# One transpose and its split moved ahead: z tile 1 before the third v/o chunk's second pair

### Which function is being tuned?

```python
h = tok(x)                                   # embedding, conv, two softmax extensions: 512 x 512
zin = layernorm(h)
z = (zin - mean(zin)) / sqrt(var(zin) + eps) * gamma + beta
q, k, v = z @ Wq, z @ Wk, z @ Wv
attn = softmax(causal(q @ k.T / sqrt(512)))
h2 = h + (attn @ v) @ Wo + zin
y = layernorm(h2)
out = h2 + dequant(int8(y) @ int8(W_ffn).T) + ffn_bias
```

### Which lines change?

On TensorE, the transpose of z tile 1 goes ahead of the third chunk of the `vo` product's second pair instead of behind it. On VectorE, the two parts of transposed tile 1 are formed directly after the low parts of `vo` tiles 0 and 1, ahead of those of tiles 2 and 3; the normalising of tile 3 moves behind the low part of `vo` tile 3. ScalarE's and GpSimd's lists stay as they are, and no operation is added or taken away.

```diff
@@ TensorE
             vo_chunk(1, 0)
             z_t(0)
             vo_chunk(1, 1)
+            z_t(1)
             vo_chunk(1, 2)
-            z_t(1)
             z_t(2)
             vo_chunk(1, 3)
             v_tile(0)
@@ VectorE
             zt_parts(0)
             vo_lo_part(0)
             vo_lo_part(1)
-            normalise(3)
+            zt_parts(1)
             vo_lo_part(2)
             vo_lo_part(3)
-            zt_parts(1)
+            normalise(3)
             zt_parts(2)
             ffn_weight_max()
             v_lo_part(0)
```

### What did one profiled run look like?

One profiled execution on the slowest core, in us unless ns is written; L12 is line 12 of the kernel. 1 busy time (PEld: TensorE's weight loads), 2 busy tenths in 40 slices (PEclk: granted clock), 3 DMA queues, 4 the chain that ended last, 5 costly groups with the idle time before them and its releaser, 6 DMA issues.

```text
span 91.7 us, 1317 instructions; the slowest of 8 cores (88.0 to 91.7 us)
## 1 busy us (share of the span) xinstructions
PE 81.2 (89%) x452; PEld 65.1 (71%) x452; DVE 63.0 (69%) x119; ACT 43.2 (47%) x93; POOL 51.0 (56%) x75
## 2 busy tenths in 40 slices
PE   5939995996999999999799999999999999998720
PEld 5926783673686778887589988979998876764400
DVE  0151684646559958969999839977468728789870
ACT  4022142616988943797225222034238568558300
POOL 5018864920599987878920260009991900858860
PEclk9996699999999999999999999999999999999995
DMA  1995811398989600000000000000000000030036
GB/s 14 253 215 158 336 54 29 136 282 257 309 255 281 197 5 0 4 4 4 0 7 0 0 0 0 0 0 0 7 0 0 0 0 0 0 114 0 0 117 226
DMA packets 4214, 7.49 MB, mean 82 GB/s; under 512 B 944, under 2 KB 1968, under 8 KB 4208
## 3 DMA queue, kind: packets, MB, share of 16 engines
q1 hardware_dynamic: 3648, 6.63, 24.8%
q10 hardware_dynamic: 432, 0.52, 1.7%
q0 software_dynamic: 128, 0.26, 0.9%
HBM read 6.36 MB, written 1.05 MB: 81 GB/s over the span
## 4 chain that ended last, share of the span: by engine, by line
PE 55%; DMA 16%; DVE 8%; ACT 7%; issue 5%; POOL 3%; SPq 1%; DVEq 0%; POOLq 0%
PE acc L642 12%; PE acc L755 9%; DMA raw_vo<-in_wvo 8%; PE tr L781 5%; DMA idx<-in_x_idx 5%; PE tr L732 5%; PE acc L732 5%; POOL xs L315 3%; PE acc L852 3%; PE tok L781 3%; DMA xs<-in_emb,idx 3%; PE acc L808 3%; PE acc L800 3%; PE acc L801 3%; ACT zt L504 2%
## 5 line engine op out<-in xcount | busy, mean ns | idle before, releaser
L335 POOL TENSOR_TENSOR wvo_lo<-raw_vo,wvo_hi 128x512 fp32r<-128x512 f32 x6 | 8.9, 1523 | 5.0 <-ACT wvo_hi L449 5.0
L449 ACT ACTIVATE wqk_hi<-acc 128x512 fp32r<-128x512 f32 x8 | 4.8, 599 | 13.8 <-PE acc L755 7.3
L642 PE MATMUL acc<-zt_hi,qk_hi 128*128 128x256 f32 x32 | 9.1, 286 | 0.0
L642 PE MATMUL acc<-zt_lo,qk_hi 128*128 128x256 f32 x32 | 9.0, 281 | 0.0
L449 ACT ACTIVATE wqk_hi<-raw_qk 128x1024 fp32r<-128x1024 f32 (+1 forms) x4 | 3.8, 952 | 11.0 <-DMA raw_qk<-in_wqk 11.0
L642 PE MATMUL acc<-zt_hi,qk_lo 128*128 128x256 f32 x32 | 9.0, 281 | 0.0
L315 POOL DMA_INDIRECT xs<-in_emb,idx x4 | 5.6, 1412 | 5.3 <-DMA idx<-in_x_idx 4.3
L919 DVE TENSOR_TENSOR wqk_lo<-acc,wqk_hi 128x512 fp32r<-128x512 f32 x8 | 5.4, 680 | 4.0 <-ACT wqk_hi L449 4.0
L504 ACT ACTIVATE zt<-tok,bet,gam 128x128 f32<-128x128 f32 x16 | 6.0, 469 | 3.5 <-PE tok L744 3.5
L375 POOL TENSOR_SCALAR raw_qk<-raw_qk 128x512 f32<-128x512 f32 x4 | 3.0, 747 | 7.5 <-issue 7.5
L755 PE MATMUL acc<-vo_hi,zt_hi 128*128 128x512 f32 x16 | 6.5, 406 | 0.7 <-DVE zt_lo L919 0.7
(11 more groups left out here) (190 smaller groups left out, 250.9 us busy)
## 6 DMA issues: line engine op xcount, KB each, us to landing
raw_vo<-in_wvo SPq DMA_DIRECT2D x4, 512.0 KB, 9.5
raw_qk<-in_wqk SPq DMA_DIRECT2D x3, 512.0 KB, 6.9
raw_qk<-in_ffn_w SPq DMA_DIRECT2D x1, 1024.0 KB, 9.8
out<-raw_vo SPq DMA_DIRECT2D x3, 256.0 KB, 2.0
raw_qk<-in_wqk SPq DMA_DIRECT2D x1, 256.0 KB, 4.6
raw_qk<-in_wqk ACTq DMA_DIRECT2D x1, 256.0 KB, 4.8
pos_sb<-in_pos SPq DMA_DIRECT2D x1, 256.0 KB, 7.5
fb_bc<-in_ffn_b SPq DMA_DIRECT2D x1, 256.0 KB, 10.0
```

The source lines that it names most:

```text
L335: pool.tensor_tensor(wvo_lo[:, c, a, :], raw_vo[:, c, a, :], wvo_hi[:, c, a, :].bitcast(F32), ALU.subtract).then_inc(wvo_lo_ready, 1)
L449: return act.activation(dst, src, ACT.Copy, **kw)
L642: ins = pe.matmul(out_ap, l, r, start=(n == 0), stop=(n == len(terms) - 1))
```

### What were the times without the change?

| what | before |
|---|---|
| median of 3 runs | 93.05 us |
| profiled execution | 93.53 us |
| span of the slowest core in it (core 6) | 91.7 us (8 cores: 88.0 to 91.7) |
| TensorE matmul busy | 81.2 us, 89% of the span |
| VectorE busy | 63.0 us, 69% |
| GpSimd busy | 51.0 us, 56% |
| ScalarE busy | 43.2 us, 47% |
| granted clock of core 6, mean | 0.969 of full speed |

### Faster or slower?

Faster: a run takes 0.92% less time than it did.

The changed kernel took 92.38 us, the median of 16 runs, against 93.12 us for the kernel before in the same comparison. The ratio is 0.9908, with a 95% interval of 0.9886 to 0.9930. On 93.12 us that is 0.86 us less (0.65 to 1.06). The forecast was 0.55 us less, to 92.5 us.

The account below looks back on a forecast made before the run. The prediction took TensorE to bound the kernel: 0.66 us of wait removed less 0.10 us of new wait gives 0.56 us less, so 93.05 - 0.55 = 92.5 us, range 92.15 to 93.0 us.

Parts of the forecast that it names:

- TensorE waits only once here: From 30 us to the feed-forward tail, TensorE's only wait is 0.66 us ahead of v_tile(1) at 44.40 us.
- the parts of tile 1 take about 1.1 us in their new place: On VectorE, the z tile 1 parts take 0.69 us (low) and 0.4 us (high), ending near 41.0 us.
- the low parts of vo tiles 2 and 3 still come in time: On VectorE they take 1.3 us, ending near 42.3 us; v_tile(0) wants the last only near 43 us.
- the whole 0.66 us goes: TensorE's wait ahead of v_tile(1), for the low part of z tile 1, vanishes entirely: 0.66 us less.
- about 0.1 us is paid: TensorE reaches moved z_t(1) at 37.12 us, normalise(1) ends near 37.2 us: a new wait of about 0.1 us.
- the gain reaches the end: TensorE has no other wait before about 84 us and the last engines follow its end: 0.55 us less overall.

### Why the direction was right and the gain was larger than forecast

**Main cause.** TensorE bounded this stretch, and had a single hole in its stream of products, ahead of the product of z tile 1 with the vo tiles. The change closes it. The stretch from the start of the v product of tile 0 to the transpose of z tile 3 fell from 6.55 us (mean of eight cores) to 5.59 us. That is 0.96 us, less 0.18 us paid ahead of it; the kernel became 0.86 us faster (0.65 to 1.06).

**That TensorE waits only once here, for the low part of z tile 1: right.** All eight cores listed that wait before, 0.6 to 0.8 us, and none lists it after. When the wait was put back in a longer form (the product of tile 1 waiting for the low part of tile 2), the kernel took 93.54 us, 0.50 us slower than the one before the change.

**That the parts of tile 1 take about 1.1 us in their new place, and the low parts of vo tiles 2 and 3 still come in time: right.** They took 1.15 us (0.43 for the high part, 0.69 for the low part, a short step between), the vo low parts took 1.39 us and ended at 41.95 us, and the quarter that needs the last of them began at 42.53 us on that core. Before the change the same two operations took 0.79 and 1.14 us, from 42.38 us on, with GpSimd's 128x512 operations beside them from 42.12 us on. So the order also moved them out of that stretch; the parts of tile 2 now stand in it (0.67 and 1.14 us), and nothing waits for them.

**That the whole 0.66 us goes: the hole went, but it was mis-sized.** This is the step that failed: it took the listed idle time, 0.66 us, for the price of the hole, which was 0.96 us on average. The listed idle time begins at the modelled end of the last product and ends when the next one starts. Products of 128x512 are recorded as 0.39 to 0.40 us long but start 0.23 to 0.24 us apart, so 0.16 us of each tail is normally covered by the next one. A hole loses that cover as well. The first product after a hole took 0.50 us in place of 0.39, and the second started 0.33 us after it in place of 0.24: another 0.1 us. Hence 0.27 us on top of what is listed, whether the mean over the cores was 0.16, 0.50, 0.69 or 1.17 us. Where the product of tile 1 was made to wait just for the high part of tile 2, no wait was listed at all and the stretch still grew by 0.29 us.

The Trainium skill says in "TensorE: Matmul & The Clock Gate", section "Step-by-step: what each phase is for", that back to back the drain of one matmul overlaps the fill of the next, and that an isolated one cannot hide its drain. The lengths in the traces fit that, with 0.39 us recorded against 0.23 us from start to start, but they are no independent proof, as the ends of products are modelled in the profile. The starts are measured: the 0.1 us of the slower restart and the whole growth of the stretch come from them alone, and only the 0.16 us of the tail depends on the modelled ends.

**That about 0.1 us is paid, as the transpose of tile 1 reaches a z tile that is not yet normalised: the wait was right, the price came to 0.18 us.** From the transpose of tile 0 to the v product of tile 0 TensorE took 5.55 to 5.70 us after 5.44 to 5.48 before. On every core the transpose of tile 1 began 0.05 to 0.06 us after the normalising of that tile ended. From the transpose of tile 0 to it TensorE took 1.84 to 1.99 us, where one transpose and six products otherwise took 1.83 to 1.84: 0.1 us on average. The rest was not in the forecast. From the transpose of tile 1 to that of tile 2 it was 1.87 to 1.88 us, 0.04 us too long, and TensorE now goes from transposes back to products once more than before.

**That the gain reaches the end: right.** From the transpose of z tile 3 to the end of the span it was 44.4 to 44.6 us before and 44.5 to 44.8 us after, 0.08 us more on average, less than the cores differ among themselves. With the sizes as measured the sum is 0.96 - 0.18 = 0.78 us in place of 0.66 - 0.10 = 0.56. Both terms were too small, and their errors partly cancel.

**The two moves are not alike.** With VectorE's new order alone and the transpose in its old place, the kernel took 92.38 us against 93.10 of its comparison, a ratio of 0.9936 (0.9906 to 0.9965), 0.60 us faster than its before. That time alone does not separate it from the full change (0.9908, 0.9886 to 0.9930); the stretch from the transpose of z tile 0 to that of z tile 3 does, with 11.46 to 11.50 us against 11.14 to 11.30, and 11.92 to 12.07 before. The v product of tile 0 then had a hole that cost 0.43 us, as VectorE sat 0.80 us waiting for ScalarE's transposed tile before it came to the vo low parts. With the transpose alone moved, the ratio was 1.0008 (0.9979 to 1.0038). By these stretches the VectorE order makes about two thirds of the gain (0.53 of 0.78 us), and the earlier transpose, worth nothing by itself, adds the rest by taking away the new hole.

**What would have led nearer.** The timeline of before holds the true size of the hole. The last product of tile 0 started at 43.34 us and the first of tile 1 at 44.40, 1.06 us apart where 0.23 is usual, and the next followed at 44.73, 0.33 us later:

```profile
43.34 0.40 PE L755 MATMUL acc<-vo_hi,zt_lo 128*128 128x512 f32 x1
44.73 0.40 PE L755 MATMUL acc<-vo_lo,zt_hi 128*128 128x512 f32 x1
```

That is 0.83 + 0.10 = 0.93 us on this core, where 0.66 us is listed.

### What carries over to other kernels?

Size a hole in TensorE's stream from the start of the last product to the start of the next and subtract the usual step, rather than take the idle time listed. Then add what the first step after it is too long. When two engines' lists are reordered together, ask which of them takes the awaited value up: moving the producer ahead was worth nothing here until its consumer was moved, and moving the consumer alone can pass the wait on to whatever stands behind it in its list.

### What did the runs show of the hardware?

- A break in a stream of 128x512 fp32r products costs 0.27 to 0.29 us more than the idle time listed, in five kernels with 0 to 1.17 us listed. Where it is listed, 0.16 us of it is the tail of the last product, as the profile models it, and about 0.1 us the slower restart.
- The same 128x512 subtraction from SBUF took 0.69 to 0.71 us on VectorE with only small operations on GpSimd beside it, and 1.06 to 1.14 us while GpSimd ran 128x512 scalings. The cast took 0.40 to 0.44 us without them. Beside them it took 0.75 to 0.88 us for tile 1 before and 0.67 to 0.68 us for tile 2 after, but only 0.41 us for tile 2 before. So GpSimd's being busy does not always slow a cast. No run changed GpSimd's work alone, so that it is the cause is read from the timelines and not shown by an experiment.
